# Attention with relative positions and a mixture of experts on eight cores: column groups of the value products, the wrapped key tile, the pace of the query-side terms, and the place of one load

## The chip, the cores and the metric

The kernel runs on the 8 NeuronCores of one Trainium2 chip. Each core computes one of the 8 batch entries, with all weights, and the cores exchange nothing. The metric is device time in microseconds (us) of the slowest core, as the median over runs.

## The reference

Per batch entry: x is 1024 x 256, 16 heads of 16 columns. xn is the layer norm of x. The output is x + attention(xn) + experts(xn).

```python
rel = jnp.clip(r[:, None] - r[None, :], -64, 64) + 64          # 1024 x 1024
content = jnp.einsum('bhld,bhmd->bhlm', q, k)
rel_k = jnp.einsum('bhld,lmd->bhlm', q, Ek[rel])
rel_q = jnp.einsum('bhmd,lmd->bhlm', k, Eq[rel])
logits = (content + rel_k + rel_q + pos_pos) * scale
attn = softmax(logits)
out = jnp.einsum('bhlm,bhmd->bhld', attn, v) + jnp.einsum('bhlm,lmd->bhld', attn, Ev[rel])
```

The expert part routes each token to 2 of 8 experts (capacity 128 each), computes gelu(x wi) wo with 1024 hidden units, and adds the results weighted by the gate.

## The kernel before

Beyond a distance of 64 the relative terms are constant. They are folded into two bases for the operands: `qa`, `ka` for keys at or behind the query tile, `qb`, `kb` for keys before it. Operands are split in bf16 parts and stacked over 96 partitions (`KR`), with three more (`ONES` to `KX`) for the row minimum. Only the 256 key columns around the diagonal (the near window) need terms of their own, which stand in `band`.

The main loop has 128 steps, one per head (16) and query tile (8), and 14 more to drain. Every engine runs the same loop over n, each with its own lags:

- TensorE: near scores of n (`scores(n, 0)`, L593), which start a step in this text; at n - 6 the probabilities of the far tiles, transposed (`far`, L606, into `tpx` and `tpy`) and two transposes of near probabilities (L622); at n - 10 the value products (`values`, L653); far scores of n + 1; then what shares the bank `aux` (near tiles transposed, L676; one slice of an expert, L690 or L698, in every odd step from 19 to 107); at last the chunks for the next group (`prefetch`).
- Value products. Four steps are a quad. For a tile c of the quad the product goes to partitions 32c to 32c + 17 of `po`, so the four tiles of a quad use four column groups of the array. Keys come in eight tiles, then `near` and `nearA`. `quad_parts` says what each of the quad's four steps issues. An fp32 product is two records in the profile. The quad's first step (n mod 4 = 2) is also the one with the transposes L676.
- The wrapped tile. Key tile 7 (`WRAP`) holds, seen from the query, 64 keys of either end. `far` computes it with two products of 64 columns, each into its own 64 partitions.
- Terms for the near window of the next four heads (a group is 32 steps). Query side: `ql_chunk` (L548) multiplies three query tiles per step by a table, from the group's step 1 on; VectorE reads them into `qlin` (L1080). `qlin` holds two heads (`j % 2`): the third head's first tile waits for `skew_out` of the first. SyncE stores a head's `qlin` to `skew` in memory (L376) and loads it back with a row pitch one less, which skews it, into `band` (L385). Key side: `rq_chunk` (L563), 8 chunks from step 16 on, added to `band` by VectorE (L1093) once all four loads are there. TensorE issues a chunk only when the one before has been read. GpSimd multiplies a tile's part of `band` by a mask (L1002), four steps ahead.
- VectorE per step: minimum over the far scores (L1290), over the near ones (L1321), add of the near window with a minimum (L1325), `nmax` (L1329), then the reads for the next group. ScalarE: `prob` (L946), the exponentials of `tpx` (L934) and `tpy` (L950, L951), and copies.
- SyncE's queue, in program order within a step: operand loads of the next group (L350, steps 0 to 7 of a group), of the next head (each 8th step, six loads), in even steps the store of two near probability tiles to `prow` (L447) once `prob_ready` allows, in odd steps the load of the same two back as `near` (L454), once the stores have landed (L452); then the skew store and load, then expert weights, three steps ahead of their use.

Of the kernel before, what the change touches and what calls it, by code (L numbers as in the profile page):

```python
# [26 lines left out]
P = 128  # L27
S, D = 1024, 256
H, HD = 16, 16
NT = S // P  # L30
# [43 lines left out]
QL_PER_STEP, QL_FROM, RQ_FROM = 3, 1, 16  # L74
QL_STEPS = -(-ST // QL_PER_STEP)
# [107 lines left out]
def build(nc, i, y):  # L183
    with ExitStack() as ctx:
# [13 lines left out]
        kb, qb = sb("kb", [KX, NH0, S], BF16), sb("qb", [KX, NH0, S], BF16)  # L198
# [67 lines left out]
        ql_view = lambda b: b[:, 0:QL_PER_STEP * NXT].rearrange("p (k x) -> p k x", k=QL_PER_STEP)  # L266
# [49 lines left out]
        def ql_tiles(n):  # L316

            k = QL_PER_STEP * (n - QL_FROM)
            return range(max(0, k), max(0, min(ST, k + QL_PER_STEP)))
# [11 lines left out]
        def skew_step(j):  # L331

            return QL_FROM - (-NT * (j + 1) // QL_PER_STEP)
# [7 lines left out]
        with nc.Block() as block:  # L341
            @block.sync
            def _(sp):
# [20 lines left out]
                def load_b(hd):  # L364
                    for dst, op in ((qb, OP_Q), (kb, OP_K)):
                        load_slots(dst[:, hd % NH0], opnd_b, op, hd, b_in[hd % NH0])
# [6 lines left out]
                def skew_store(g, j):  # L373

                    sp.wait_ge(ql_ready, QL_STEPS * g + skew_step(j) - QL_FROM)
# [11 lines left out]
                def prefetch(g, n):  # L387
                    for j in range(GH):
                        if n == skew_step(j):
                            skew_store(g, j)  # L390
                        if n == skew_step(j) + LOAD_LAG[j]:
                            skew_load(g, j)
# [38 lines left out]
                def step(n):  # L431
# [16 lines left out]
                    k = n - LW - 1  # L448
# [88 lines left out]
            def _(pe):  # L537
                t_ = nc.tensor

                def ql_chunk(g, n, to):  # L540

                    for q in ql_tiles(n):
# [5 lines left out]
                        last = t_.matmul(ql_view(to)[:, q % QL_PER_STEP, :], queries, table, start=True, stop=True)  # L548
# [17 lines left out]
                def prefetch(g, n):  # L566

                    ge(pe, ql_ready, QL_STEPS * g + min(n - QL_FROM, QL_STEPS))
                    if ql_tiles(n):
# [6 lines left out]
                def scores(n, half):  # L576
# [7 lines left out]
                    keys = ka[0:KR, par, j, PAD:PAD + S], kb[0:KR, s0]  # L584
# [11 lines left out]
                def far(k, to, first, last_place, col):  # L596
# [5 lines left out]
                    keys = ka[:, par, j, PAD:PAD + S], kb[:, s0]  # L602
                    for at in range(first, last_place):
                        p0, c0 = 0, col + (at - first) * P
                        for base, key, count in spans(t, key_tile(t, at)):
                            last = t_.matmul(to[p0:p0 + count, c0:c0 + P], keys[base][:, key:key + count], queries[base], start=True, stop=True)  # L606
                            p0 += count
# [18 lines left out]
                over = lambda keys, rows: [(what, c) for what in keys for c in rows]  # L626
# [794 lines left out]
```

## Time and profile before

| | us |
|---|---|
| median of 3 runs | 593.52 |
| the runs | 583.2, 593.52, 594.39 |
| the profiled execution, time | 580.75 |
| its span, slowest core (4) | 578.9 |
| spans of the other cores | 569.6 to 576.3 |
| busy on that core: PE, DVE, ACT, POOL | 489.0, 358.4, 293.8, 280.4 |

All rows are of core 4. The mean granted clock of its TensorE was 0.867 of full speed. The prologue (layer norm, projections, first group) takes 81 us until the main loop, the loop's 128 steps end at about 550 us. A chain view follows the work that ended last backwards; a wait in brackets names who ended an idle stretch. TensorE's records overlap: each lasts some 0.2 to 0.3 us from issue to end, so differences of starts, not durations, give the pace.

### The profile page before, as it was taken

The page shows a single profiled execution, that of the slowest core. Times are in us where ns is not written, and L with a number is a line of the kernel's source. Part 1 is how long each engine was busy: PE and PEld are TensorE (multiplying, and loading weights), DVE is VectorE, ACT ScalarE, POOL GpSimd, SP SyncE. Part 2 cuts the span into 40 slices and gives each one's busy share as a digit, 9 for nine tenths or more (in the row PEclk, how much of TensorE's full clock was granted, in tenths as well). Part 3 has the DMA queues.
Part 4 walks back from the last instruction along what each step waited for, and adds up shares of the span by engine and source line. Part 5 has one row for each costly group of instructions (what it writes and reads, how often), then busy time and mean ns, then how long its engine had stood idle before and what let it go on. Part 6 is the DMA issues. An engine that isn't in the chain of part 4 may idle for free.

```text
span 578.9 us, 16085 instructions; the slowest of 8 cores (569.6 to 578.9 us)
## 1 busy us (share of the span) xinstructions
PE 489.0 (84%) x5846; PEld 374.2 (65%) x5846; DVE 358.4 (62%) x1060; ACT 293.8 (51%) x705; POOL 280.4 (48%) x424
## 2 busy tenths in 40 slices
PE   0799944467999999749999998869999999999866
PEld 0568722245687788538888786658888877766544
DVE  4787667644665768535656666447566676567525
ACT  1204415243555766416665765337466676667543
POOL 9111287825425555234355664326544663489511
PEclk9965756555888999779999999679999999999889
DMA  8068843656433355578553545677635525556863
GB/s 249 24 221 242 173 136 131 213 191 219 141 99 109 119 154 152 163 199 304 140 157 108 166 126 156 205 209 240 181 87 160 156 75 147 150 149 111 59 89 104
DMA packets 82116, 89.91 MB, mean 155 GB/s; under 512 B 7687, under 2 KB 63477, under 8 KB 82040
## 3 DMA queue, kind: packets, MB, share of 16 engines
q1 hardware_dynamic: 80504, 85.74, 49.8%
q0 software_dynamic: 1536, 3.15, 4.9%
q8 instruction: 48, 0.79, 0.6%
q14 instruction: 28, 0.23, 0.2%
HBM read 53.93 MB, written 35.98 MB: 155 GB/s over the span
## 4 chain that ended last, share of the span: by engine, by line
PE 57%; DMA 16%; DVE 9%; SPq 7%; ACT 5%; issue 4%; POOL 0%; DVEq 0%; another core or an unknown queue 0%; POOLq 0%; ACTq 0%
PE po L653 15%; PE lg L593 7%; PE tpx L606 6%; PE tpy L622 6%; DMA skew<-qlin 6%; SPq L350 5%; DMA prow<-prob 5%; PE aux L698 4%; PE pk L563 4%; PE aux L690 4%; PE tpy L606 3%; PE aux L676 2%; PE pk L548 2%; DVE qlin L1080 1%; DMA qa<-opnd_a 1%
## 5 line engine op out<-in xcount | busy, mean ns | idle before, releaser
L934 ACT ACTIVATE probT<-tpx 128x512 f32<-128x512 f32 x128 | 77.2, 603 | 116.4 <-PE tpx L606 112.4
L1290 DVE TENSOR_REDUCE least<-lg 128x1 f32<-128x512 f32 x128 | 88.1, 688 | 71.1 <-PE lg L593 67.5
L1002 POOL TENSOR_TENSOR near_band<-band,consts 128x256 f32<-128x256 f32 x128 | 91.7, 730 | 33.7 <-DVE least L1325 33.0
L653 PE MATMUL po<-probT,vb 128*18 128x128 f32 x2048 | 104.5, 291 | 2.5 <-ACT out L941 1.2
L946 ACT ACTIVATE prob<-lg,nmax 128x256 f32<-128x256 f32 x128 | 60.4, 472 | 48.4 <-DVE nmax L1329 37.4
L1321 DVE TENSOR_REDUCE least<-lg 128x1 f32<-128x256 f32 (+1 forms) x128 | 54.9, 429 | 48.1 <-PE lg L593 46.3
L653 PEld LDWEIGHTS po<-probT,vb 128*18 128x18 f32 x2048 | 71.2, 102 | 20.1 <-issue 8.2
L593 PE MATMUL lg<-kb,qb 96*128 96x384 bf16 (+2 forms) x224 | 66.5, 316 | 7.8 <-DMA kb<-opnd_b 7.8
L593 PE MATMUL lg<-ka,qa 96*128 96x128 bf16 (+5 forms) x288 | 71.6, 280 | 0.1
L1028 POOL TENSOR_SCALAR mfull<-nmax 128x4 f32<-128x4 f32 x32 | 8.8, 274 | 124.4 <-DVE nmax L1329 124.3
L622 PE MATMUL tpy<-consts,prob 128*128 128x128 f32 x256 | 58.3, 312 | 5.3 <-ACT probT L951 4.2
L950 ACT ACTIVATE probT<-tpy 128x256 f32<-128x256 f32 x128 | 48.5, 379 | 11.9 <-PE tpy L606 10.6
L1080 DVE SCALAR_TENSOR_TENSOR qlin<-consts,pk 128x128 f32<-128x128 f32 x105 | 30.9, 347 | 37.4 <-DMA skew<-qlin 35.3
L1325 DVE CUSTOM_DVE_ANT_0 lg<-lg,near_band 128x256 f32<-128x256 f32 (+1 forms) x128 | 52.3, 409 | 0.6
L548 PE MATMUL pk<-tabq,qa 96*128 96x129 bf16 x96 | 13.5, 260 | 43.8 <-DVE qlin L1080 38.7
L1042 POOL TENSOR_TENSOR nearA<-nearT,consts 128x512 f32<-128x512 f32 x32 | 40.8, 1276 | 18.1 <-ACT nearT L822 18.1
L951 ACT COPY probT<-tpy 128x256 f32<-128x256 f32 x128 | 48.0, 375 | 0.0
L606 PE MATMUL tpx<-qa,ka 99*128 99x128 bf16 (+1 forms) x352 | 47.3, 235 | 0.5 <-ACT probT L934 0.5
L622 PEld LDWEIGHTS tpy<-consts,prob 128*128 128x128 f32 x256 | 27.2, 148 | 26.2 <-issue 16.6
L548 PEld LDWEIGHTS pk<-tabq,qa 96*128 96x128 bf16 x96 | 7.7, 111 | 50.7 <-DVE qlin L1080 43.3
L606 PE MATMUL tpy<-qb,kb 99*128 99x128 bf16 (+1 forms) x208 | 34.8, 237 | 4.4 <-issue 4.4
L1050 POOL TENSOR_TENSOR hw<-hx 128x512 f32<-128x512 f32 x16 | 16.6, 1040 | 44.1 <-ACT hx L835 43.9
(189 smaller groups left out, 996.3 us busy)
## 6 DMA issues: line engine op xcount, KB each, us to landing
prow<-prob SPq DMA_DIRECT2D x96, 128.0 KB
band<-skew SPq DMA_DIRECT2D x16, 576.0 KB, 5.4
near<-prow SPq DMA_DIRECT2D x64, 128.0 KB
wi<-in_wi SPq DMA_DIRECT2D x16, 512.0 KB, 5.2
xn<-in_wo SPq DMA_DIRECT2D x16, 512.0 KB, 5.8
skew<-qlin SPq DMA_DIRECT2D x14, 512.0 KB, 5.5
prow<-prob SPq DMA_DIRECT2D x32, 96.0 KB
qb<-opnd_b SPq DMA_DIRECT2D x16, 96.0 KB
```

Source lines behind the costliest of these rows:

```text
L593: last = t_.matmul(to[:, col:col + count], queries[base], keys[base][:, key:key + count], start=True, stop=True)
L606: last = t_.matmul(to[p0:p0 + count, c0:c0 + P], keys[base][:, key:key + count], queries[base], start=True, stop=True)
L622: t_.transpose(tpy[:, a * P:(a + 1) * P], prob[:, k % NR, a * P:(a + 1) * P], ident[:])
L653: last = t_.matmul(po[CG * c:CG * c + VW, 0:P], table, probs, start=what == 0, stop=what == "nearA")
L934: a.activation(places(NT // 2, NT), tpx[:], ACT.Exp, scale=-1.0).then_inc(tpx_read, 1)
L946: a.activation(prob[:, n % NR], bank(near_bank(n))[:, 0:WIN], ACT.Exp, bias=nmax[:, n % NM:n % NM + 1], scale=-1.0).then_inc(prob_ready, 1)
L950: a.activation(places(NEAR, NT // 2), tpy[:, NEAR * P:], ACT.Exp, scale=-1.0)
L951: a.copy(places(0, NEAR), tpy[:, 0:NEAR * P]).then_inc(tpy_read, 1)
L1002: p.tensor_tensor(near_band[:, n % NW], band[:, hd % NB, t * P:t * P + WIN], inside[:], ALU.mult).then_inc(unfolded, 1)
L1290: v.tensor_reduce(found[:, 0:1], bank(far_bank(n)), AX.X, ALU.min).then_inc(far_least, 1)
L1321: v.tensor_reduce(found[:, 1:2], yb[:, end:], AX.X, ALU.min)
L1325: v.tensor_tensor_reduce(yb[:, at:end], yb[:, at:end], near_band[:, n % NW, at:end], 1.0, HUGE, ALU.add, ALU.min, accum_out=found[:, 2:3]) ...
```

## The change

- `values`: the quad's first step issues no value products; the second has key tiles 0 to 3 for all four query tiles (32 records), the third has 4 to 7 (32 records), the fourth as before. All waits for `probT` stand ahead of the second step's products.
- `far`: the wrapped tile is the sum of two products of 128 columns, one per base, accumulated in PSUM. For this `kb` gets 64 more columns; there and in the 64 columns ahead of `ka` the operands and the three rows of ones are zero, set by GpSimd in the prologue.
- Query-side chunks take two tiles a step (three still for the first group, which is made in the prologue), over 16 steps; the skew stores move to the group's steps 5, 9, 13 and 17, and key-side chunks start at step 20.
- SyncE loads `near` for k in step k + 4 instead of k + 3, behind the `prow` store of k + 2.

```diff
@@ -71,8 +71,7 @@
 END = STEPS + LOUT - 2
-QL_PER_STEP, QL_FROM, RQ_FROM = 3, 1, 16
-QL_STEPS = -(-ST // QL_PER_STEP)
+QL_MOST, QL_FROM, RQ_FROM = 3, 1, 20
@@ -195,7 +194,7 @@
         ka, qa = sb("ka", [KX, 2, GH, S + 2 * PAD], BF16), sb("qa", [KX, 2, GH, S], BF16)
-        kb, qb = sb("kb", [KX, NH0, S], BF16), sb("qb", [KX, NH0, S], BF16)
+        kb, qb = sb("kb", [KX, NH0, S + PAD], BF16), sb("qb", [KX, NH0, S], BF16)
@@ -313,10 +312,22 @@
-        def ql_tiles(n):
-            k = QL_PER_STEP * (n - QL_FROM)
-            return range(max(0, k), max(0, min(ST, k + QL_PER_STEP)))
+        def ql_width(g):
+            return QL_MOST if g == 0 else 2
+        def ql_steps(g):
+            return -(-ST // ql_width(g))
+        def ql_before(g):
+            return sum(ql_steps(m) for m in range(g))
+        def ql_tiles(g, n):
+            k = ql_width(g) * (n - QL_FROM)
+            return range(max(0, k), max(0, min(ST, k + ql_width(g))))
@@ -328,9 +339,9 @@
-        def skew_step(j):
-            return QL_FROM - (-NT * (j + 1) // QL_PER_STEP)
+        def skew_step(g, j):
+            return QL_FROM - (-NT * (j + 1) // ql_width(g))
@@ -363,7 +374,7 @@
                     for dst, op in ((qb, OP_Q), (kb, OP_K)):
-                        load_slots(dst[:, hd % NH0], opnd_b, op, hd, b_in[hd % NH0])
+                        load_slots(dst[:, hd % NH0, 0:S], opnd_b, op, hd, b_in[hd % NH0])
@@ -372,7 +383,7 @@
-                    sp.wait_ge(ql_ready, QL_STEPS * g + skew_step(j) - QL_FROM)
+                    sp.wait_ge(ql_ready, ql_before(g) + skew_step(g, j) - QL_FROM)
@@ -386,9 +397,9 @@
                     for j in range(GH):
-                        if n == skew_step(j):
+                        if n == skew_step(g, j):
                             skew_store(g, j)
-                        if n == skew_step(j) + LOAD_LAG[j]:
+                        if n == skew_step(g, j) + LOAD_LAG[j]:
@@ -445,7 +456,7 @@
                             sp.dma_start(prow[m % NP][:, col:col + z - a], prob[:, m % NR, col:col + z - a]).then_inc(win_out[k // 2 % (NR // 2)], 16)
-                    k = n - LW - 1
+                    k = n - LW - 2
@@ -539,13 +550,13 @@
-                    for q in ql_tiles(n):
+                    for q in ql_tiles(g, n):
                         j, row = q // NT, slice(q % NT * P, (q % NT + 1) * P)
                         if g and q % NT == 0:
                             pe.wait_ge(qa_in[j], 48 * g)
                         queries, table = (qa[0:KR, g % 2, j, row], tabq[:]) if g else (proj[0:GH * HD, 0, row], tabq_first[:, j])
-                        last = t_.matmul(ql_view(to)[:, q % QL_PER_STEP, :], queries, table, start=True, stop=True)
+                        last = t_.matmul(ql_view(to)[:, q % ql_width(g), :], queries, table, start=True, stop=True)
@@ -565,8 +576,8 @@
-                    ge(pe, ql_ready, QL_STEPS * g + min(n - QL_FROM, QL_STEPS))
-                    if ql_tiles(n):
+                    ge(pe, ql_ready, ql_before(g) + min(n - QL_FROM, ql_steps(g)))
+                    if ql_tiles(g, n):
@@ -581,7 +592,7 @@
                     queries = qa[0:KR, par, j, row], qb[0:KR, s0, row]
-                    keys = ka[0:KR, par, j, PAD:PAD + S], kb[0:KR, s0]
+                    keys = ka[0:KR, par, j, PAD:PAD + S], kb[0:KR, s0, 0:S]
@@ -599,12 +610,14 @@
                     par, j, s0 = hd // GH % 2, hd % GH, hd % NH0
                     row = slice(t * P, (t + 1) * P)
                     queries = qa[:, par, j, row], qb[:, s0, row]
-                    keys = ka[:, par, j, PAD:PAD + S], kb[:, s0]
+                    keys = ka[:, par, j, PAD:PAD + S], kb[:, s0, 0:S]
+                    ends = (1, kb[:, s0, S - PAD:S + PAD]), (0, ka[:, par, j, 0:2 * PAD])
                     for at in range(first, last_place):
-                        p0, c0 = 0, col + (at - first) * P
-                        for base, key, count in spans(t, key_tile(t, at)):
-                            last = t_.matmul(to[p0:p0 + count, c0:c0 + P], keys[base][:, key:key + count], queries[base], start=True, stop=True)
-                            p0 += count
+                        c0, u = col + (at - first) * P, key_tile(t, at)
+                        tiles = ends if u == WRAP else [(base, keys[base][:, key:key + P]) for base, key, _ in spans(t, u)]
+                        for m, (base, tile) in enumerate(tiles):
+                            last = t_.matmul(to[:, c0:c0 + P], tile, queries[base], start=m == 0, stop=m == len(tiles) - 1)
                     return last
                 def far_probs(k):
@@ -623,25 +636,19 @@
                     far(k, tpy, NEAR, NT // 2, NEAR * P).then_inc(tpy_done, 1)
-                over = lambda keys, rows: [(what, c) for what in keys for c in rows]
-                first_rows, last_row, all_rows = range(QD - 1), (QD - 1,), range(QD)
-                quad_parts = (over((0, 1, 2), first_rows), over((3, 4), first_rows) + over((0, 1, 2, 3, 4), last_row),
-                              over((5, 6, 7), all_rows), over(("near", "nearA"), all_rows))
+                quad_parts = (), (0, 1, 2, 3), (4, 5, 6, 7), ("near", "nearA")
                 def values(k):
                     q, at = divmod(k, QD)
                     hd = q // 2
-                    if at == 0:
+                    if 0 in quad_parts[at]:
                         ge(pe, out_ready, q)
-                        pe.wait_ge(tpx_read, QD * (q + 1) - 1)
-                        pe.wait_ge(tpy_read, QD * (q + 1) - 1)
-                    if at == QD - 1:
+                        pe.wait_ge(tpx_read, QD * (q + 1))
+                        pe.wait_ge(tpy_read, QD * (q + 1))
+                    if "near" in quad_parts[at]:
                         pe.wait_ge(near_read, q + 1)
                         pe.wait_ge(nearA_ready, q + 1)
-                    if at == 1:
-                        pe.wait_ge(tpx_read, QD * (q + 1))
-                        pe.wait_ge(tpy_read, QD * (q + 1))
-                    for what, c in quad_parts[at]:
+                    for what, c in [(what, c) for what in quad_parts[at] for c in range(QD)]:
                         tile = QD * q + c
                         t = tile % NT
                         if what == "near":
@@ -968,9 +975,12 @@
                 pool.drain()
+                p.memset(kb[0:KR, :, S:S + PAD], 0.0)
                 p.memset(ka[ONES:KX], 1.0)
+                p.memset(kb[ONES:KX], 1.0)
                 pool.drain()
-                p.memset(kb[ONES:KX], 1.0).then_inc(rows_set, 1)
+                p.memset(kb[ONES:KX, :, S:S + PAD], 0.0)
+                p.memset(ka[ONES:KX, :, :, 0:PAD], 0.0).then_inc(rows_set, 1)
@@ -1070,13 +1080,13 @@
                 def ql_read(g, n, frm):
-                    dve.wait_ge(ql_done, QL_STEPS * g + n - QL_FROM + 1)
-                    for q in ql_tiles(n):
+                    dve.wait_ge(ql_done, ql_before(g) + n - QL_FROM + 1)
+                    for q in ql_tiles(g, n):
                         j, t = divmod(q, NT)
                         if t == 0 and g:
                             dve.wait_ge(*((skew_out[j - 2], 16 * (g + 1)) if j >= 2 else (skew_out[j + 2 if g > 1 else j], 16 * g)))
-                        got = ql_view(frm)[:, q % QL_PER_STEP]
+                        got = ql_view(frm)[:, q % ql_width(g)]
```

## Rows read from the trace of the kernel before

**Rows 1.** The page, part 2: TensorE's busy tenths and clock, 40 slices

```profile
PE   0799944467999999749999998869999999999866
...
PEclk9965756555888999779999999679999999999889
```

**Rows 2.** The list of waits: us in total, times, longest

```profile
PE pk L548 <- DVE qlin L1080: 39.0, 14, 7.7
...
DVE qlin L1080 <- DMA skew<-qlin: 35.3, 6, 9.2
...
SPq L452 <- DMA prow<-prob: 134.2, 58, 8.7
```

**Rows 3.** Timeline, 245 to 257 us: start, us, instruction, idle before

```profile
245.79 1.86 SPq L350 DMA_DIRECT2D kb<-opnd_b  x3
...
248.63 0.97 SPq L376 DMA_DIRECT2D skew<-qlin  x1
...
255.81 0.88 DVE L1080 SCALAR_TENSOR_TENSOR qlin<-consts,pk 128x128 f32<-128x128 f32 x3 [7.66 <-DMA skew<-qlin]
...
256.75 0.51 PE L548 MATMUL pk<-tabq,qa 96*128 96x129 bf16 x3 [7.70 <-DVE qlin L1080]
```

**Rows 4.** Windows: length, busy PE, PEld, DVE, ACT, POOL, clock, DMA share

```profile
207.89:264.27 56.38, 44.68 (x542) 34.90 (x540) 32.02 (x103) 26.05 (x65) 25.46 (x42) 0.85 0.62 181
264.27:334.24 69.97, 69.52 (x968) 57.64 (x966) 45.37 (x131) 44.02 (x109) 35.79 (x60) 1.00 0.55 162
```

**Rows 5.** Instructions on the tensor skew: DMA from issue to landing

```profile
DMA to landing us min/median/max: 2.8/5.4/8.5
```

**Rows 6.** The chain that ended last: start, us, what

```profile
163.18 1.46 PE po L653 x22
...
286.57 0.92 PE pk L563 x16
```

**Rows 7.** Timeline of TensorE, the hole of the first group

```profile
133.41 0.51 PE L548 MATMUL pk<-tabq,qa 96*128 96x129 bf16 x3 [7.14 <-DVE qlin L1080]
```

**Rows 8.** Timeline of TensorE, 453 to 458 us, value chunks

```profile
453.63 0.24 PE L593 MATMUL lg<-ka,qa 96*128 96x192 bf16 x1
...
454.03 0.84 PE L653 MATMUL po<-probT,vb 128*18 128x128 f32 x18
454.80 0.44 PE L622 MATMUL tpy<-consts,prob 128*128 128x128 f32 x2
...
456.11 0.30 PE L593 MATMUL lg<-ka,qa 96*128 96x320 bf16 x1
456.34 1.31 PE L653 MATMUL po<-probT,vb 128*18 128x128 f32 x22
457.58 0.51 PE L606 MATMUL tpx<-qb,kb 99*128 99x128 bf16 x4
```

**Rows 9.** Timeline of TensorE, 449 to 452 us, transposes and far tiles

```profile
449.09 0.44 PE L622 MATMUL tpy<-consts,prob 128*128 128x128 f32 x2
...
449.70 0.44 PE L593 MATMUL lg<-ka,qa 96*128 96x512 bf16 x2
...
451.12 0.41 PE L622 MATMUL tpy<-consts,prob 128*128 128x128 f32 x2
...
451.48 0.38 PE L593 MATMUL lg<-ka,qa 96*128 96x512 bf16 x1
```

**Rows 10.** Timeline of TensorE in the last stage

```profile
523.08 0.41 PE L622 MATMUL tpy<-consts,prob 128*128 128x128 f32 x2 [0.72 <-ACT probT L951]
```

**Rows 11.** Timeline, 354 to 357 us, a step with query chunks

```profile
354.03 0.25 PE L593 MATMUL lg<-ka,qa 96*128 96x192 bf16 x1
...
355.76 0.87 DVE L1080 SCALAR_TENSOR_TENSOR qlin<-consts,pk 128x128 f32<-128x128 f32 x3
...
356.68 0.34 PE L548 MATMUL pk<-tabq,qa 96*128 96x129 bf16 x3 [0.27 <-DVE qlin L1080]
```

**Rows 12.** Windows, columns as in the fourth group

```profile
145.10:183.60 38.50, 37.91 (x502) 29.96 (x500) 23.54 (x75) 21.07 (x52) 16.59 (x31) 0.81 0.38 116
```

More of the change, by code:

```diff
@@ L265, in build @@
         bank = lambda b: lg[:, b * 512:(b + 1) * 512]
-        ql_view = lambda b: b[:, 0:QL_PER_STEP * NXT].rearrange("p (k x) -> p k x", k=QL_PER_STEP)
+        ql_view = lambda b: b[:, 0:QL_MOST * NXT].rearrange("p (k x) -> p k x", k=QL_MOST)
         first_bank = lambda k: (pk, po)[k % 2]
@@ L727, in _ @@
                 pe.wait_ge(a_proj, 2)
-                for c in range(QL_STEPS):
+                for c in range(ql_steps(0)):
                     ge(pe, ql_ready, c - 1)
@@ L748, in _ @@
                 project(2)
-                ge(pe, ql_ready, QL_STEPS)
+                ge(pe, ql_ready, ql_steps(0))
                 for k in range(NCH):
@@ L1096, in prefetch @@
                 def prefetch(g, n):
-                    if ql_tiles(n):
+                    if ql_tiles(g, n):
                         ql_read(g, n, pk)
@@ L1209, in _ @@
                 project_a(0)
-                for c in range(QL_STEPS):
+                for c in range(ql_steps(0)):
                     ql_read(0, QL_FROM + c, first_bank(c))
```

## The prediction

> **What bounds the kernel now.** I read the spans of the cores first (the table above has them: within 10 us of each other, so one core can be read for all), then the page's busy tenths [rows 1]. TensorE is at nine tenths almost throughout the main part; it drops in slices 6 to 10, 17 to 18 and 25 to 27 of 40, and the granted clock drops with it. So there are two kinds of time: dense stretches bounded by TensorE, and holes.
>
> The list of waits names the holes [rows 2]. TensorE waits 39.0 us for VectorE's `qlin` reads (L548 <- L1080), and VectorE's `qlin` writes wait 35.3 us in 6 places for the transfer `skew<-qlin`. The 6 places are three groups times two: `qlin` has two buffers, so the first tile of a group's third head waits until the first head's table is stored, and the fourth head's until the second is. The timeline of one hole [rows 3] shows why the store is late: SyncE had operand issues in front of it (three of `kb`, 1.86 us, a set for `qb` before them), and issued the store at 248.63; VectorE went on at 255.81, after 7.66 us idle, TensorE at 256.75 after 7.70. SyncE itself is late because each `near` load waits for the `prow` store issued just before it, 134.2 us in 58 waits [rows 2].
>
> The windows give the price of holes with their slow clock [rows 4]: the 12 steps with a pair of them take 56.38 us at clock 0.85, the 20 steps behind them 69.97 us at 1.00.
>
> **Part 1, query-side terms at two tiles a step.** The 32 tiles of a group take 16 steps, not 11. The stores of the four tables move from the group's steps 4, 7, 9, 12 to 5, 9, 13, 17, and the third head's first tile from step 6 to 9, the fourth's from 9 to 13. So four steps lie between store and reuse, where there were two. These transfers land after 2.8 to 8.5 us, median 5.4 [rows 5]; four steps of 3.1 are 12. I expect all six waits to go. What that is worth: the 20 later steps hold 8 key-side chunks of 0.92 us [rows 6], so (69.97 - 7.4)/20 = 3.13 us is a step without them. Twelve such steps plus 10 query chunks of 0.17 (three products of 0.06) make 39.3: a group gains 56.4 - 39.3 = 17 us, two groups 34. The first group's hole (7.14 us on TensorE, [rows 7]) lies where the clock is at its half level (1.2 GHz) anyway, so I count 8 us with what is around it. Together **-42 us**; the other bound is half of it, if the stores stay as late as now.
>
> The price: the last table is stored at step 17 and its fold is read from step 20 on (it was 12 and 16). Store plus load are 2 x 5.4 us and issue, 11.5; three steps and the first part of the next are about 11. I take 1 us a group, **+3 us** (by the 8.5 us landing it would be 6 a group). GpSimd's unfolding of the next group now waits for the last key chunk at step 28, not 24; its product is read four steps later, 12 us for an instruction of under 1: hidden.
>
> **Part 2, near tiles loaded one step later.** The load of tile k now stands behind the store of k+2, so the store of k has two steps to land where it had none, and most of the 134.2 us of SyncE's waits go. That costs other engines nothing: TensorE transposes the tiles four steps after the load. Its worth is in Part 1 (the skew store no longer stands behind that wait). SyncE's own issuing remains: in a group's first eight steps 8 operand loads like that of 1.86 us [rows 3], two more with a step's `kb` and `qb`, and the `prow` and `near` pairs are some 25 us, as much as 8 steps take. So it stays 3 to 6 us late there, and expert weights, issued three steps ahead, may come late: **+2 us**.
>
> **Part 3, full column groups for values.** Per four tiles TensorE runs chunks of 18, 22 and 24 records, two records a product. Three column groups share the first; in the second, five products go to the fourth group alone, 10 records in a row; in the third all four have 6. From a chunk's start to the next work it takes 0.77 us for 6 records deep (454.03 to 454.80) and 1.24 for 10 deep (456.34 to 457.58) [rows 8], so a record of depth is (1.24 - 0.77)/4 = 0.12, and the third chunk is taken like the first. The changed kernel has two chunks 8 deep, 1.01 us each, instead of 0.77 + 1.24 + 0.77: 0.76 us less, and one change into the 18-column form less, 0.1. **0.86 us per four tiles**, 28 us in all if each lies on the path.
>
> **Part 4, the wrapped tile by accumulation.** Two 64-column products become two of 128 columns. Two transposes and two tiles take 0.36 us without a wrapped tile (451.12 to 451.48), 0.61 with one (449.09 to 449.70) [rows 9]. A plain product more is 0.06, so the new form costs 0.42: 0.16 to 0.19 less. Six of eight tiles have it: 96 x 0.16 = 15 us, 0.48 per four tiles. The rule beside it: the Trainium skill, TensorEngine Tiling (Array Packing), Key Properties, says that different tiles load and multiply in parallel. By that alone the pair costs one product now and two afterwards, 96 x 0.06 = +5 us instead of -15. The same section says that a change of tiling mode drains the engine, and the row's 0.25 us is on that side.
>
> **How much of Parts 3 and 4 lies on the path.** Together 1.34 us per four tiles, 43 us. Two things stand behind TensorE in the step that loses its chunk:
> - In the last stage, without expert work, it waits 0.72 us for ScalarE's `probT` copy even behind an 18-record chunk [rows 10]; without the chunk nearly 0.8 more. There about 0.5 of 1.34 remains.
> - With query chunks, TensorE waits in each step for VectorE's read of the chunk before. The near scores of a step start at 354.03, the reads end at 356.63, the next chunk starts at 356.68 [rows 11]: 2.65 us, and 0.4 to 0.5 until the next step's. With two tiles 0.29 and 0.06 go, so a step is not shorter than 2.4 to 2.8 us. The step that loses its chunk has 2.48 us of work now (453.63 to 456.11, [rows 8]), 1.7 afterwards, so 0.9 of the gain is lost and 0.45 remains. The key-side steps are bound alike (0.7 of reading, 0.92 of chunk): 0.45.
>
> Eight quads of a group are 4 with query chunks, 2 with key chunks, 2 free: 6 x 0.45 + 2 x 1.34 = 5.4, three groups 16. Of the last eight, 2 have expert work and 6 not: 2.7 + 3 = 6. Together **-22 us** (bounds 0 and -43). The added memsets cover a few hundred elements in three partitions beside VectorE's work in the prologue: +1 us as bound, and I take it.
>
> **Sum** against the profiled execution, 578.9 us of span and 580.75 of time: -42 - 22 + 3 + 2 + 1 = -58, so 521 and **523 us**. The runs shown have a median of 593.5, 2.2% above the profiled one, and a lowest of 583.2. I put half of that ratio on it: **529 us**.
>
> **Rivals.**
> - *All of TensorE's saving counts*, because the waits behind it overlap: -42 - 43 + 6 = -79, 502 in the profile, about 507 as measured. For it: VectorE is busy 45.37 of 69.97 us in a dense stretch [rows 4]. Against it: the 0.72 us wait [rows 10]. Chance 0.14.
> - *The holes move*: SyncE stays late by its own issuing, and skew stores, the last table's return or `near` hold TensorE at other steps. Half of the 42 stays: 544 in the profile, 550. For it: 25 us of issuing in 25. Against it: the 134 us of waiting that go. Chance 0.17.
> - *The clock follows*: from 145.1 to 183.6 the granted clock was 0.81 although TensorE was busy 37.91 of 38.50 us [rows 12], and a 22-record chunk took 1.46 us there [rows 6] against 1.24 later, 18% more. If that level held through the dense 300 us, of which half or more is bound by such products, it is +27 to +54 us, about 565. Against it: later stretches as dense had 1.00 [rows 4]. The Trainium skill, TensorE: Matmul & The Clock Gate, Part 1, knows a peak-current limiter at 13/16 once three cores of a die run dense matmuls; by it the 0.81 would be the rule. Chance 0.07.
> - *Slower*: `near` arrives late for its transposes in every quad. It has four steps, 12 us, and lands in 2.8 to 8.5 (skew's figure), so SyncE would have to lag by over a step everywhere; the time is the old one from 58/32 = 1.8 us a quad, and 2% slower at 2.2, about 606. In the dense stretches SyncE has time to catch up. Chance 0.03.
>
> **Chances.** My forecast has 0.55, and 0.04 goes to a result near the old time (stores late and Parts 3 and 4 hidden). The range of 505 to 556 takes in most of the first and the second rival; my own case alone spans 516 to 542. About 2% is what a measurement of this kernel tells from no change. Faster 0.93, same 0.04, slower 0.03.
>
> **What would show it.** Part 1: no idle time of L1080 behind `skew<-qlin`, clock near 1.00 in the twelve first steps of a group, 38 to 41 us for them. Part 2: SyncE's waits at the `near` load below 30 us. Part 3: chunks of 32 records, about 1.0 us. Part 4: no 64-column rows of L606. The bound behind: TensorE idle before L622 behind L951 in the last stage, over 1 us a quad, and in pieces of half a microsecond before L548 behind L1080. It would be wrong if the key chunks wait for `band<-skew`, L676 for `near`, or the clock sits at 0.81 in the dense stretches.

## The result, and the profile after

| | before | after |
|---|---|---|
| median of the runs | 592.86 us (577.6 to 599.7, 10 runs) | 555.78 us (549.6 to 558.0, 10 runs) |
| ratio | | 0.956, 95% interval 0.948 to 0.963 |
| profiled execution, longest core | span 578.9, time 580.75 | span 550.3, time 552.2 |
| waits behind `skew<-qlin` on VectorE | 35.3 us | 2.0 us |
| values, busy time of TensorE (`po<-probT,vb`) | 104.5 us | 73.9 us |

In some executions, more of the kernel before, the cores of one die have a lower granted clock and take some per cent longer; the ratios, and the times in the section on the experiments, leave these out, and the medians of this table take all. So the ratio is the one to read, and the profiled executions agree with it. Their spans fell by 28.6 us, where the sum had 58: half of the gain. In the ratio it is 4.4%, where 523 of 580.75 would have been 9.9%. The median of 555.8 us lies at the upper edge of the range, 556: the range holds it by what it took in of the rivals, not by the forecast's own case, which spans 516 to 542.

The page, part 2, with TensorE's busy tenths and clock, answers to [rows 1], here and below for core 0:

```profile
PE   0699965587989997779999997689899989878566
...
PEclk9965756567888999789999998879899999999887
```

The 4 of slice 18 is now a 7, but slice 16, which was a 9, is one too. The second dip, slices 25 to 27, reads 9, 6, 8 where it read 8, 8, 6, and slice 22, which was a 9, is a 7. The clock still drops to 7 or 8 at both. The list of waits says who is waited for now. First the compute engines (ACT is ScalarE, PE TensorE):

```profile
ACT hx L842 <- PE aux L697: 29.2, 16, 6.4
...
PE pk L559 <- DVE qlin L1090: 13.9, 18, 1.7
...
PE tpy L635 <- ACT probT L958: 12.5, 22, 1.4
...
PE aux L697 <- issue: 9.9, 4, 3.9
...
PE aux L705 <- issue: 8.4, 4, 3.3
```

and SyncE's own:

```profile
SPq L454 <- ACT prob L953: 118.3, 32, 7.6
SPq L463 <- DMA prow<-prob: 25.7, 13, 5.3
...
SPq L394 <- DMA skew<-qlin: 13.2, 5, 4.8
```

L559 waits 13.9 us in 18 pieces where it waited 39.0 in 14 ([rows 2]; L548 then), and SyncE's 134.2 us at the `near` load are 25.7. Behind `skew<-qlin`, the store of a table, VectorE waits once, for 2.0 us. The 18.3 us in 8 places before L697 and L705, the expert products, are new (1.1 us in one place before); "issue" says only that no semaphore event of another engine fits, so a transfer is likely, and the timeline of the second group's first steps fits the weights. SyncE:

```profile
204.40 7.33 SPq L361 DMA_DIRECT2D ka<-opnd_a  x6
...
217.80 1.72 SPq L458 DMA_DIRECT2D prow<-prob  x2
219.62 0.40 SPq L465 DMA_DIRECT2D near<-prow  x1
220.06 0.50 SPq L387 DMA_DIRECT2D skew<-qlin  x1
220.61 0.43 SPq L419 DMA_DIRECT2D wi<-in_wi  x1
221.14 1.89 SPq L361 DMA_DIRECT2D ka<-opnd_a  x3
223.08 2.50 SPq L361 DMA_DIRECT2D qb<-opnd_b  x3
225.62 2.26 SPq L361 DMA_DIRECT2D kb<-opnd_b  x3
227.99 1.07 SPq L458 DMA_DIRECT2D prow<-prob  x2
229.16 0.47 SPq L465 DMA_DIRECT2D near<-prow  x1
229.73 1.03 SPq L396 DMA_DIRECT2D band<-skew  x1
230.81 0.60 SPq L431 DMA_DIRECT2D xn<-in_wo  x1
231.46 4.12 SPq L437 DMA_DIRECT2D eout<-eres  x1
```

and TensorE:

```profile
228.62 3.75 PE L697 MATMUL aux<-xinT,wi 128*128 128x128 f32 x16 [3.89 <-issue]
...
241.05 3.20 PE L705 MATMUL aux<-xn,hid 128*128 128x128 f32 x16 [3.32 <-issue]
```

SyncE has no gap to speak of in the 18 us from 217.80: each issue begins when the one before ends. The weights `wi` go out at 220.61, and this load takes 7.9 us to land, so the product starts at 228.62, after 3.89 us idle; `wo` (read here as `xn<-in_wo`) goes out at 230.81 and the product behind it starts at 241.05. The slow clock is part of the bill: these two chunks of sixteen products take 3.75 and 3.20 us at a granted clock of 0.50 and 0.60, and such a chunk takes 1.95 us at 1.00 (at 267.11).

The windows that answer to [rows 4] (TensorE's steps 32 to 44 and 44 to 64):

```profile
192.82:244.36 51.54, 40.58 (x531) 34.12 (x530) 29.66 (x93) 26.04 (x66) 26.28 (x42) 0.91 0.60 184
244.36:311.79 67.43, 64.46 (x977) 55.82 (x975) 47.44 (x141) 43.63 (x109) 34.85 (x60) 0.99 0.61 181
```

Twelve first steps: 56.4 us became 51.5, not 39. The sizes of the small things came out as forecast. TensorE in the last stage, which answers to [rows 8 to 10]:

```profile
483.14 0.41 PE L635 MATMUL tpy<-consts,prob 128*128 128x128 f32 x2 [1.38 <-ACT probT L958]
...
484.65 1.07 PE L660 MATMUL po<-probT,vb 128*18 128x128 f32 x32
485.65 0.40 PE L620 MATMUL tpx<-qa,ka 99*128 99x128 bf16 x4
485.89 0.39 PE L635 MATMUL tpy<-consts,prob 128*128 128x128 f32 x2
486.11 0.28 PE L620 MATMUL tpy<-qb,kb 99*128 99x128 bf16 x2
486.23 0.22 PE L620 MATMUL tpy<-qa,ka 99*128 99x128 bf16 x1
486.28 0.19 PE L604 MATMUL lg<-kb,qb 96*128 96x64 bf16 x1
```

A value chunk of 32 records takes 1.00 us to the next work (1.01 forecast); two transposes with a wrapped tile 0.39 (0.42; it was 0.61); and the copy `probT` is waited for 1.38 us.

### The profile page after: what moved, and what is told of

The parts are those of the page before. It is cut to its first block, busy times and chain, and to the rows that moved or that the text cites. A ratio compares the mean times of both kernels' runs of the same rounds, so it can differ in the third digit from the quotient of the medians.

```text
span 550.3 us, 16057 instructions; the slowest of 8 cores (542.4 to 550.3 us)
## 1 busy us (share of the span) xinstructions
PE 451.3 (82%) x5846; PEld 364.6 (66%) x5846; DVE 349.0 (63%) x1060; ACT 291.6 (53%) x705; POOL 282.3 (51%) x427
## 3 DMA queue, kind: packets, MB, share of 16 engines
q1 hardware_dynamic: 80504, 85.74, 50.9%
## 4 chain that ended last, share of the span: by engine, by line
PE 49%; DVE 13%; DMA 13%; issue 8%; POOL 7%; SPq 4%; ACT 4%; DVEq 1%; POOLq 0%; ACTq 0%
PE po L660 10%; PE aux L697 6%; PE lg L604 6%; PE aux L705 6%; PE tpy L635 4%; PE pk L574 4%; PE tpx L620 4%; DMA band<-eout,row_from 3%; SPq L361 2%; PE pk L559 2%; POOL near_band L1012 2%; DVE least L1331 2%; DVE lg L1335 2%; PE tpy L620 2%; DMA skew<-qlin 2%
## 5 line engine op out<-in xcount | busy, mean ns | idle before, releaser
L660 PE MATMUL po<-probT,vb 128*18 128x128 f32 x2048 | 73.9, 288 | 4.2 <-issue 4.2
L635 PE MATMUL tpy<-consts,prob 128*128 128x128 f32 x256 | 55.9, 302 | 13.3 <-ACT probT L958 12.5
L660 PEld LDWEIGHTS po<-probT,vb 128*18 128x18 f32 x2048 | 53.8, 102 | 15.1 <-issue 10.8
L1052 POOL TENSOR_TENSOR nearA<-nearT,consts 128x512 f32<-128x512 f32 x32 | 40.8, 1276 | 22.6 <-ACT nearT L829 22.6
L635 PEld LDWEIGHTS tpy<-consts,prob 128*128 128x128 f32 x256 | 27.2, 148 | 27.3 <-issue 12.7
L697 PE MATMUL aux<-xinT,wi 128*128 128x128 f32 x256 | 37.1, 307 | 9.9 <-issue 9.9
L620 PE MATMUL tpx<-qa,ka 99*128 99x128 bf16 x352 | 41.1, 232 | 3.3 <-DVE acc L1292 2.1
L697 PEld LDWEIGHTS aux<-xinT,wi 128*128 128x128 f32 x256 | 35.9, 220 | 11.4 <-issue 11.0
L705 PE MATMUL aux<-xn,hid 128*128 128x128 f32 x256 | 35.1, 296 | 8.4 <-issue 8.4
L705 PEld LDWEIGHTS aux<-xn,hid 128*128 128x128 f32 x256 | 33.8, 209 | 9.8 <-issue 9.5
```

Of the source, the lines that this page charges most:

```text
L620: last = t_.matmul(to[:, c0:c0 + P], tile, queries[base], start=m == 0, stop=m == len(tiles) - 1)
L635: t_.transpose(tpy[:, a * P:(a + 1) * P], prob[:, k % NR, a * P:(a + 1) * P], ident[:])
L660: last = t_.matmul(po[CG * c:CG * c + VW, 0:P], table, probs, start=what == 0, stop=what == "nearA")
L697: last = t_.matmul(aux[:, f * CAP:(f + 1) * CAP], wi[:, k % 2, h, f * P:(f + 1) * P], xinT[:, e % 2, h], start=h == 0, stop=h == DH - 1)
L705: last = t_.matmul(aux[:, 0:P], hid[:, e % 2, f, :], wo[:, k % 2, f, :], start=f == 0, stop=f == FT - 1)
```

## The experiments

Times are medians. The kernel before had 583.4, 577.1, 576.5 and 578.6 us beside e1 to e4, e5 to e8, e9 to e12, e13 to e16, so ratios compare better across these sets than times. A ratio without an interval is the quotient of the time with the one of the kernel before beside it, from few executions. A stretch is the median over the eight cores of the time between TensorE's first score products of two steps; steps 8 to 32, left out, took 89.2 us before and 84.9 after. The last two columns add up, also per core, the gaps over 0.25 us between TensorE's products from step 8 on: those in front of the expert products and the transposes of their input, and those in front of the query-side products.

| kernel | us | ratio (95%) | 0-8 | 32-44 | 44-64 | 64-76 | 76-96 | 96-127 | gaps expert | gaps query |
|---|---|---|---|---|---|---|---|---|---|---|
| before | 576.5 to 583.4 | | 33.8 | 57.1 | 70.0 | 55.8 | 69.5 | 86.8 | 1.0 | 31.6 |
| after | 554.3 | 0.956 (.948-.963) | 27.7 | 51.3 | 67.6 | 50.5 | 70.0 | 82.5 | 23.2 | 8.8 |
| e1 | 563.5 | 0.967 (.960-.973) | 31.7 | 54.7 | 66.3 | 56.0 | 66.6 | 82.3 | 2.0 | 40.8 |
| e2 | 565.5 | 0.969 (.959-.978) | 27.2 | 53.5 | 70.2 | 50.9 | 69.2 | 88.7 | 26.1 | 10.1 |
| e3 | 560.2 | 0.962 (.954-.970) | 27.7 | 52.8 | 69.2 | 50.4 | 70.4 | 82.6 | 20.8 | 4.4 |
| e4 | 562.0 | 0.964 (.957-.971) | 27.4 | 52.1 | 69.4 | 50.6 | 71.0 | 87.9 | 21.0 | 8.8 |
| e5 | 545.5 | 0.945 | 27.1 | 40.0 | 76.7 | 39.7 | 75.9 | 83.5 | 9.1 | 8.8 |
| e6 | 541.0 | 0.938 | 27.3 | 44.6 | 69.9 | 43.9 | 72.3 | 82.1 | 18.8 | 9.7 |
| e7 | 541.0 | 0.937 | 27.4 | 46.8 | 67.4 | 44.8 | 67.0 | 82.3 | 13.2 | 9.4 |
| e8 | 542.7 | 0.940 | 27.3 | 37.4 | 78.6 | 38.4 | 77.6 | 82.5 | 10.3 | 8.9 |
| e9 | 536.3 | 0.930 (.925-.934) | 27.5 | 37.3 | 72.5 | 40.6 | 75.6 | 83.6 | 12.4 | 9.3 |
| e10 | 540.5 | 0.937 (.933-.941) | 27.2 | 43.4 | 68.6 | 44.2 | 76.0 | 83.3 | 19.4 | 9.5 |
| e11 | 550.1 | 0.953 (.949-.956) | 27.4 | 39.2 | 73.7 | 41.6 | 77.0 | 85.7 | 7.0 | 3.1 |
| e12 | 572.8 | 0.993 (.990-.997) | 30.6 | 55.4 | 70.0 | 53.3 | 69.5 | 87.7 | 0.0 | 34.7 |
| e13 | 584.7 | 1.012 (1.007-1.016) | 31.4 | 57.8 | 70.0 | 56.3 | 69.6 | 86.6 | 1.4 | 38.6 |
| e14 | 550.4 | 0.951 | 30.7 | 49.7 | 66.0 | 49.9 | 70.2 | 82.3 | 3.7 | 28.6 |
| e15 | 539.0 | 0.932 | 27.3 | 37.3 | 73.4 | 40.6 | 75.5 | 83.0 | 12.5 | 9.6 |
| e16 | 547.7 | 0.946 (.943-.950) | 27.2 | 37.3 | 75.7 | 40.6 | 77.7 | 85.8 | 15.4 | 9.4 |

**e1 to e4: one part undone each, in the changed kernel.**

```
e1 -            return QL_MOST if g == 0 else 2        -QL_MOST, QL_FROM, RQ_FROM = 3, 1, 20
   +            return QL_MOST                         +QL_MOST, QL_FROM, RQ_FROM = 3, 1, 16
e2 -                    k = n - LW - 2
   +                    k = n - LW - 1
e3 -                quad_parts = (), (0, 1, 2, 3), (4, 5, 6, 7), ("near", "nearA")
   +                (the lists and waits of the kernel before)
e4 -                        tiles = ends if u == WRAP else [...]
   +                        (two products of 64 columns, start=True, stop=True, as before)
```

> The changed kernel with the pace of the query-side terms undone (three tiles a step for every group, key-side chunks from step 16). The changed kernel stands at 0.956 of the time before. Theory Q (the holes went because of the slower pace, and the gain is smaller because something else came late): the skew holes come back, at least 20 us, ratio 0.99 or more. Rival S (the holes went because SyncE no longer waits for each prow store; the pace matters little): the stores go out up to two steps earlier than in the kernel before, L1090 waits under 10 us in all for skew<-qlin, ratio 0.95 to 0.965.

> The changed kernel with the near load back in step k + 3. Theory Q: with four steps of slack the skew stores are in time all the same, no holes at L1090, but SyncE waits its 130 us again and the expert weights behind those waits come later: ratio 0.965 to 0.98. Rival S: SyncE's waits are the cause of the holes, wherever they are: holes at L1090 and at the expert products, ratio 0.98 or more. If SyncE's waits never mattered: 0.956.

> The changed kernel with the old split of the value products over the four steps of a quad. Forecast's working: 0.86 us a quad on TensorE, of which about a half lies on the path, 14 us, ratio 0.98. Theory that it all counts: 28 us, ratio 1.00. Theory that it is hidden behind VectorE, ScalarE and the new holes: 0.956 to 0.962.

> The changed kernel with the wrapped tile as two products of 64 columns again. Forecast's working: 0.16 us each, 96 of them, of which a half lies on the path: 8 us, ratio 0.97. If all counts: 15 us, 0.982. By the rule that column tiles run in parallel, undoing it gains 5 us: 0.948.

Taken by the ratios to the kernel before, undoing a part costs 1.1, 1.3, 0.7 and 0.8% (6, 8, 4 and 5 us); all four together are 4.4%. The intervals overlap that of the changed kernel, so no single one of these four numbers is shown by the times alone; the traces say more, and e1's most. Its waits:

```profile
PE pk L559 <- DVE qlin L1090: 47.6, 16, 11.0
...
DVE qlin L1090 <- DMA skew<-qlin: 35.0, 6, 10.2
```

The six waits of [rows 2] are back at their old size, and the gaps at the expert products are gone (2.0 us against 23.2). So the two tiles a step do remove the table waits, as forecast, and what stood hidden behind them takes their place: the gain of Part 1 in the changed kernel is the difference of the two holes. In e2 the waits of SyncE at the `near` load are back (166.1 us in 59), but of the six table waits only one (6.4 us, on the profiled core): the pace removes them, with or without Part 2. One `near` came 17.5 us late for L683.

**e5 to e8: what makes the expert weights late.** e5 issues `wi` and `wo` five steps ahead instead of three; e6 spreads the eight operand sets of a group over 14 steps; e7 loads 16 columns of each later slice instead of all, so it leaves out most of the weights and its output is not right; e8 is e5 and e6.

```
e5 -                    ahead = moe_slice(n + 3)
   +                    ahead = moe_slice(n + 5)      (wi and wo; the experts' input stays at 3)
e6 -                    order = [("q", 0), ("q", 1), ("q", 2), ("k", 0), ("k", 1), ("k", 2), ("q", 3), ("k", 3)]
   +                    order = {0: ("q", 0), 1: ("q", 1), 3: ("k", 0), 5: ("q", 2), 7: ("k", 1), 9: ("q", 3), 11: ("k", 2), 13: ("k", 3)}
e7 +                        cut = UW if k < 2 else 16   (UW is 512; and P, 128, or 16 for wo)
```

> The changed kernel, with the expert weights issued five steps ahead of their use instead of three (same queue, same transfers). Theory W (the gain was lost because the weights now come late, and they do because SyncE's queue is behind): the waits before L697 and L705 (23 us over a core by gaps in TensorE's record) fall below 8 us, ratio 0.93 to 0.94. Rival D (the transfers themselves are slow, the DMA rings are full): the weights land as late, or something else behind them does, ratio 0.95 or more. Rival V (VectorE and ScalarE bound the steps anyway): ratio 0.95, with the waits gone.

> The changed kernel, with the eight operand loads of the next group spread over the group's steps 0 to 13 instead of 0 to 7. Theory W: SyncE is on time again from step 34 on, skew stores and weights come in time: waits at the experts below 10 us, ratio 0.93 to 0.94. Rival D: the same bytes, spread, help as well, 0.93 to 0.94, so this run tells W and D together from V (0.95).

> The changed kernel, but from the second expert on each weight load brings only 16 columns (the products use what is left of the first expert's weights). The issues stay where they are in SyncE's queue; the transfers shrink to an eighth or less. If lateness is in the queue (W): the waits before the expert products shrink by the transfer alone, from 23 us to about 10, since issue at two steps of lag still leaves one step and landing is short; ratio 0.935 to 0.945. If it is in the transfers (D): all waits go and other transfers get faster too, ratio 0.92. If V: 0.95.

> The changed kernel with both: weights five steps ahead and operand loads spread over 14 steps. W: no hole left at the experts or at L1090, the first twelve steps of the later groups take 40 to 42 us, ratio 0.92 to 0.93. V: they take 45 or more and the ratio is 0.945.

All four shorten the twelve first steps. With few of their bytes (e7) the weights still leave 13.2 of 23.2 us of gaps, and the steps take 46.8 and 44.8 us, so it is not only the transfer: the issue comes late. Issued two steps earlier (e5) the steps take 40.0 and 39.7, with both edits (e8) 37.4 and 38.4. That is about the 38 to 41 us of the forecast. What is left in the column of expert gaps is mostly the input, which keeps its three steps of lead: the list of e8's profiled core 3 has no wait before the products with weights, L698 and L706, and these before the transposes of the input:

```profile
PE aux L690 <- DMA xin<-ein: 11.4, 3, 6.5
```

But the steps behind grow, in e8 from 67.6 to 78.6 and from 70.0 to 77.6, so that e8 is no faster than e6. The timeline of e8 on core 3, SyncE first:

```profile
254.97 0.47 SPq L387 DMA_DIRECT2D skew<-qlin  x1
255.49 0.43 SPq L419 DMA_DIRECT2D wi<-in_wi  x1
255.96 0.83 SPq L438 DMA_DIRECT2D eout<-eres  x1
260.79 0.33 SPq L396 DMA_DIRECT2D band<-skew  x1
```

VectorE:

```profile
266.71 0.69 DVE L1104 TENSOR_TENSOR band<-pk,band 128x512 f32<-128x512 f32 x1 [5.43 <-DMA band<-skew]
```

and TensorE:

```profile
267.55 1.08 PE L575 MATMUL pk<-ka,tabk 99*128 99x32 bf16 x16 [4.75 <-DVE band L1104]
```

The last table is stored at 254.97, loaded at 260.79 and folded at 266.71: 11.7 us, and TensorE stands still for 4.75 of them. It is the return of the last table, the price in Part 1, and one part of the 11 us. In the changed kernel it cost little (3.1 us of waiting), as I read it because TensorE itself was late there.

**e9, e10: the key-side chunks two steps later**, on e8 and on e6.

```
-QL_MOST, QL_FROM, RQ_FROM = 3, 1, 20
+QL_MOST, QL_FROM, RQ_FROM = 3, 1, 22
```

> e8 (expert weights five steps ahead, operand loads one set per two steps) with the key-side chunks two steps later (from step 22 of a group, not 20). In e8 the steps 44 to 64 of the profile took 78.6 us where the changed kernel has 67.6, with one hole of 4.75 us in front of the product of a key-side chunk, behind VectorE's fold that waited 5.43 us for band<-skew: that load was issued at 260.79, 3.5 us after its place, behind the wait for the table's store. Theory A (the return of the last table is what is late now, the term priced at 3 us in the forecast): the hole goes in both groups, 44-64 falls from 78.6 to about 70 and 76-96 from 77.6 to about 70, and the time from 542.7 to 525 to 532. Theory B (something else on the queues holds those steps, the fold only shows it): the steps stay at 76 to 79 and the time within 3 us of e8.

> e6 (operand loads spread, weights as in the changed kernel) with the key-side chunks from step 22. Theory A: e6 had 44.6 and 43.9 us in the first twelve steps and only 2 us more than the changed kernel in 44-64 and 76-96, so the last table's return is not late there by much: at most 3 us better than e6's 541.7. Theory B (the key-side chunks are late behind the table in every version): 8 us or more better than e6.

e9 is the fastest version, 0.930 of the kernel before where the change alone has 0.956. The hole goes: 78.6 becomes 72.5, and 77.6 becomes 75.6. Neither comes down to theory A's 70, and the time of 536.3 is above its 525 to 532; what is left on the profiled core are waits for the experts' input (9.5 us in 3), for one `near` (5.1) and before the product with the row minima (L672, 9.4 us in 5). On e6 (e10) the same edit brings little, 541.0 and 540.5 us, as A had it. e9's twelve first steps:

```profile
190.46:227.70 37.24, 34.55 (x515) 29.04 (x512) 29.09 (x94) 24.31 (x63) 24.72 (x41) 1.00 0.72 212
227.70:300.48 72.78, 65.77 (x979) 57.05 (x979) 46.69 (x140) 44.47 (x111) 34.83 (x60) 0.98 0.68 194
```

Clock 1.00 and 37.2 us: what the forecast had for the changed kernel.

**e11: e9 with values and wrapped tile as before** (the edits of e3 and e4).

> e9 with the value chunks and the wrapped tile as before the change. Theory A (the two savings count as far as TensorE is dense, and were hidden in the changed kernel behind the holes, where undoing them one at a time cost 4 and 6 us): both undone together cost 22 us or a little less, 15 to 22, since e9 has few holes. Theory B (they are hidden behind the waits for reads of the banks, whatever SyncE does): under 12 us.

13.8 us more than e9, between the two theories' numbers: with SyncE on time Parts 3 and 4 are worth more than undone alone in the changed kernel, and still less than the 22 of the forecast. In the last stage SyncE plays no part, and the steps of the three kernels can be laid side by side (medians over the cores, steps 112 to 115, no expert work): before 10.37, after 10.14, e3 10.14, e4 10.34 us; steps 116 to 119: 10.29, 9.78, 9.74 and 10.29. e3, with the old value chunks, is as fast there as the changed kernel, and e4, with the old wrapped tile, as slow as the kernel before. **The value chunks bring nothing there**; the wrapped tile brings all of it, 0.2 to 0.5 us a quad.

**e12, e13: the kernel before with SyncE's edits alone.** e12 takes e8's; e13 has an order that suits three tiles a step:

```
e13 +                    order = {0: ("q", 0), 1: ("q", 1), 2: ("q", 2), 4: ("k", 0), 6: ("q", 3), 8: ("k", 1), 10: ("k", 2), 12: ("k", 3)}
```

> The kernel before with SyncE's two edits of e8 alone (weights five steps ahead, operand loads spread); nothing of the change. Theory A (with three tiles a step the table has two steps between store and reuse, and the store stands behind the wait for the prow store): the holes behind skew<-qlin shrink by half or so, since no operand loads stand in front of the store any more, 57.1 and 55.8 us in the first twelve steps become about 50, and the time 575 to 585. Theory B (the operand loads in front of the store were all of it, and the pace of the tiles did nothing): the holes go and the time is 560 to 570.

> The kernel before with expert weights five steps ahead and the operand loads spread in an order that suits three tiles a step: queries at steps 0, 1, 2 and 6, as before, keys at 4, 8, 10, 12. In e12 the fourth head's queries were loaded at step 9, where its first tile is taken, and TensorE waited 32.5 us for them, so e12 said nothing of the table stores. Theory A (two steps between store and reuse are too short, and each near load holds SyncE until the prow store has landed): the holes behind skew<-qlin come back, 50 to 56 us in the first twelve steps of a group, ratio to before 0.97 to 1.00. Theory B (only the issues in front of the store were late; the pace of the tiles is worth little): the holes go, 40 to 44 us, ratio 0.94 to 0.96.

e12 doesn't answer the question. Its gaps are of another kind: the fourth head's queries are loaded at step 9 and its first tile is taken at step 9. One group of the view by line shows it:

```profile
L549 PE MATMUL pk<-tabq,qa 96*128 96x129 bf16 x96 | 13.3, 252 | 46.6 <-DMA qa<-opnd_a 32.5 <-DVE qlin L1081 10.1 <-issue 3.9
```

e13, with the queries in time, has the old waits back in full:

```profile
PE pk L549 <- DVE qlin L1081: 44.3, 13, 12.2
DVE qlin L1081 <- DMA skew<-qlin: 41.1, 6, 12.5
```

SyncE waits 160.2 us for `prow` there. So loading operands and weights in this order is worth nothing without the change (ratio 1.012). With the change, and the key-side chunks two steps later, it gives 0.932 (e15 below) against 0.956.

**e14 to e16: Parts 1 and 2 taken from e9.** e15 is e9 with e13's order of operand loads, e14 the same with `ql_width` always at QL_MOST, e16 is e9 with `k = n - LW - 1`.

> e9 with the operand loads in e13's order and the query-side tiles back at three a step. Theory A: each of the two groups loses 8 to 16 us in its first twelve steps to holes behind skew<-qlin, and the time is 15 us or more over e15. Theory B: within 5 us of e15.

> e9 with the operand loads in e13's order, tiles at two a step: the partner of e14. Queries come three steps earlier than in e9, four sets of operands before step 7. Both theories: within 5 us of e9, its ratio to before 0.925 to 0.94; a little worse if the density of issues in the first six steps counts.

> e9 with the near tiles loaded at the old step. Undone in the changed kernel this cost 12 us. Theory A (SyncE's waits for the prow store are what makes everything behind them late, and e9 has more slack there): 5 to 12 us over e9, SyncE's waits at that load from 34 back to 100 us or more. Theory B (with early weights and spread loads SyncE can afford the waits): within 3 us of e9.

e15 stays with e9 (0.932 and 0.930). e14 is 11 us over e15, less than the 15 that theory A asked for. Its first twelve steps lose 12.4 and 9.3 us, as A had it, but the steps behind win back 7.4 and 5.3, which A did not have: with the first tiles done earlier, steps 44 to 64 take 66.0 us where e15 needs 73.4. That is what the slower pace costs in the steps behind, with the key-side chunks at step 22 in both kernels; a part of it may be that e14's transfers catch up during its holes, which is not shown. On e14's profiled core:

```profile
PE pk L560 <- DVE qlin L1091: 36.1, 16, 9.7
...
DVE qlin L1091 <- DMA skew<-qlin: 20.2, 3, 8.6
```

e16 costs 1.7% by the ratios (10 us) against e9, with SyncE's waits at 144.8 us where e9 has 34.5. Its twelve first steps don't change at all; the 2 to 4 us come in each of the other stretches from step 8 on. On its profiled core the experts' input is waited for 16.0 us (e9 9.5) and one `near` 11.8 us.

## Why the prediction was wrong

The sign held and most mechanisms did; the size of the gain did not. Of the 29 us that are missing, 23 stand in steps 32 to 44 and 64 to 76. By its own steps:

- **Part 1, the six waits go: right.** 35.3 us behind `skew<-qlin` became 2.0, and 31.6 us of gaps before the query-side products 8.8. e1 brings them back.
- **Part 1, "twelve steps of 3.13 + 10 chunks = 39.3", -17 us a group: this is the step that failed**, together with Part 2's "+2 us for late expert weights". The 39 us were right for a TensorE that nothing else holds up (e8 37.4 and 38.4, e9 37.3 and 40.6), but the changed kernel takes 51.3 and 50.5: it gained 5.8 and 5.3 us, 11 together and not 34. The forecast had counted SyncE's 25 us of issues in 25 us of steps, saw that it stays 3 to 6 us late, and put 2 us on it. Late is late at *each* of four expert products a group (holes up to 3.9 us), and the stretch with the holes has a clock of 0.91, not 1.00. Measured: expert gaps 1.0 before, 23.2 after. e5, e6 and e7 each take part of them away; e8 leaves only those before the input. The first group was right: steps 0 to 8 fell by 6.1 us of the 8 forecast for it with what is around it.
- **The price of the last table's return, +3: right for the changed kernel** (3.1 us of waiting on `band<-skew` in one place) and mostly hidden until TensorE was on time. In e8 it was 5 us a hole; two steps of lag more (e9) removed it.
- **The 20 steps behind: a term put at nothing.** The sum priced the twelve steps with ten chunks of three products. The changed kernel has eleven of two there, which is near enough, and five more in steps 44 to 48 that no term has. With the slower pace the steps behind take 7.4 and 5.3 us longer (e15 against e14); how much of it is these five chunks no run here separates.
- **Part 2: its mechanism right, its worth missed.** 25.7 us at the `near` load (below 30 forecast). The forecast put its worth in the table store alone, which hardly needs it (e2: one wait of 6.4 us came back); e16 prices it at 10 us, where input and `near` come late.
- **Part 3: chunks right (1.00 us), worth too high.** 104.5 us of busy time fell to 73.9, and undone alone it costs some 4 us, within the noise; in the last stage it brings nothing at all. The time goes into the wait for `probT` (1.38 us), as the part on the path had said, but that part kept 0.5 of 1.34 us a quad, and the four plain quads of steps 104 to 119 gained 0.38, all of it the wrapped tile's.
- **Part 4: right.** 0.39 us with a wrapped tile against 0.61, where 0.42 was forecast. The rule that was weighed against it (the Trainium skill, TensorEngine Tiling (Array Packing), Key Properties: tiles run in parallel) would have made it a loss of 5 us; the trace and e4, slower by 0.2 to 0.5 us a quad in steps 112 to 119, don't agree with that use of it.
- **Parts 3 and 4 on the path, 22 us**: 14 with SyncE on time (e11), some 9 in the changed kernel (e3 and e4 added).
- **Memsets:** the stretch before step 0 is 78.9 us before and 78.4 after: nothing, where 1 was taken.

Of the rivals, *the holes move* was the one that happened, at the expert weights, which its list ("skew stores, the last table's return or `near`") did not name: 552 in the profile, where it said 544. The clock did not follow: 0.99 in the dense stretch of core 0, and 1.00 on all eight cores from 270 to 330 us, with TensorE busy 56 to 57 of the 60 us.

In the stretches between step 32 and 96 the forecast took off 41 us (34 for the waits, 11 for Parts 3 and 4, less 4 of price and weights); the changed kernel has 13.0, e9 26.4. What is still missing in e9, 15 us, is not divided up by a run of its own; what is there for it: the pace's cost in the steps behind (e14), a part of Parts 3 and 4 (e11), and the experts' input.

## What to carry to other kernels

When a wait is removed, list every transfer that stands behind the same queue in the same stretch, and ask of each when it lands against when it is needed in the *shortened* schedule. A queue that is full for a dozen steps makes all of its users late at once, and the first one removed only uncovers the next: here the table store, then the expert weights, then the last table's return. Two repairs (this change, 4.4% alone, and SyncE's order, nothing alone) can be worth more than their sum, here 7.0% with the key-side chunks moved too; undo them one at a time in the *best* version, not in the first.

## What the runs showed of the hardware that was not expected

- Issuing a transfer isn't of constant cost for SyncE: one `eout<-eres` took 0.83 us (e8, 255.96) and one 4.12 (the changed kernel, 231.46), a pair of `prow` stores 0.83 to 1.72 in the changed kernel's 24 us from 204, and the first of the six `ka` issues at 204.40 took 3.57, where the median one takes 0.63. The long ones stand in stretches of issues without a gap, but so does the short `eout<-eres`. That a dense stretch delays itself is my reading, not tested alone.
- Weights cut to an eighth of their columns or less (e7) left over half of the gaps (13.2 of 23.2 us): when a transfer is issued counts, and not only its size.
- Forecast, but worth keeping: value products in four full column groups take 1.00 us for 32 records, 8 deep in each group, against 1.24 for 22 records with 10 in one group ([rows 8]). In these chunks the deepest group sets the time, not the number of records.
